# Dense chunks a group ahead, a shorter tail, and one-hot constants in PSUM, in a GNN layer

### What does this kernel compute?

```python
h = jnp.maximum(_layernorm(x, axis=-1), 0.0)
# _L0_gnn_ref(h, edge_attr, edge_index, ...):
src, dst = edge_index
msg = jnp.concatenate([h[src], edge_attr], axis=-1)      # (400000, 80)
msg = jax.nn.gelu(msg @ W1 + b1) @ W2 + b2
agg = jax.ops.segment_sum(msg, dst, num_segments=12500)
h2 = jnp.concatenate([h, agg], axis=-1) @ W3 + b3
mu, var = mean(h2), mean((h2 - mu) ** 2)                 # over the 64 features
h2 = (h2 - mu) * jax.lax.rsqrt(var + LN_EPS) * ln_scale + ln_bias
out = x + jax.nn.gelu(h2) + h
```

### What does the change do?

- The constants `iota`, `lane_key` and a column holding the window's width 64 are copied once to PSUM bank 4, and VectorE's comparisons and the shift of `dst` read them there. No other work uses this bank in the groups.
- The tables of `src` and of the edges are split on the host into those of gathered chunks (main) and of the others (side). 564 chunks are gathered and 51 are dense.
- A dense chunk's bursts run one group ahead of its consumption, which comes in place 2 of the next group. Fourteen plain chunks (`PRE`) now come ahead of the groups instead of fifteen after them; the last ten of them hold the first dense chunk's bursts. The last dense chunk is consumed as the last chunk of all.
- The next burst's one-hots are built ahead of the wait for the gathered rows, and each tile's dense product has a PSUM place of its own in three banks. The table's copy is laid out feature by feature.
- The tail: `r` is stored to the output early, `q` is brought back in blocks during `PRE` (the last one after the last burst), updates come in units of ten nodes, VectorE does all of the scale and shift, and GpSimd adds the result to the output with accumulating DMAs.

```diff
-UNIT = 4
-UNITS = 5
+UNIT = 10
+UNITS = 2
+UPDS = 3
-PLAIN = 3
+TURN = 2
...
-        ps_edge = [bank(0), bank(5), bank(6)]
-        ps_seg = bank(1)
+        ps_edge = [bank(0), bank(1), bank(2)]
+        ps_seg = bank(3)
+        ps_iota, ps_lane_key, ps_width = bank(4)[:, 0:W], bank(4)[:, W:W + A1], bank(4)[:, W + A1:W + A1 + 1]
-        ps_dense = [bank(4), bank(7)]
-        ps_upd = [bank(2 + u) for u in range(UNITS)]
+        ps_dense = [bank(5), bank(6), bank(5), bank(6), bank(7)]
+        ps_upd = [bank(b, 2) for b in (0, 2, 5)]
...
# SyncE
-                sp.dma_start(r_dram[lo:hi, :], xr[lo:hi, :]).then_inc(r_stored, 16)
+                sp.dma_start(out_v[lo:hi, :], xr[lo:hi, :]).then_inc(r_stored, 16)
...
-            for lo, hi in parts:
-                sp.dma_start(hq[lo:hi, :], q_dram[lo:hi, :]).then_inc(reloaded, 16)
-                sp.dma_start(xr[lo:hi, :], r_dram[lo:hi, :]).then_inc(reloaded, 16)
+            for j in range(PRE):
...
+                if j % 2 == 0 and j // 2 < FB - 1:
+                    load_q(j // 2, q_back)
...
+            sp.wait_ge(burst_done, STEPS * DENSE)
+            load_q(FB - 1, last_q_back)
...
# GpSimd
-            for i in range(FB - 2):
-                shift(i)
-            for i in range(FB - 1):
-                residual(i)
+            pool.wait_ge(r_stored, 32)
+            for i in range(FB):
                 pool.wait_ge(gelu_ready, i + 1)
+                nc.gpsimd.dma_start(out_v[:, final_cols(i)], y_blk[i], accum_op=ALU.add).then_inc(out_stored, 16)
...
# ScalarE
+            nc.scalar.copy(ps_iota, iota[:]).then_inc(tables_copied, 1)
+            nc.scalar.copy(ps_lane_key, lane_key[:]).then_inc(tables_copied, 1)
+            nc.scalar.copy(ps_width, width[:]).then_inc(tables_copied, 1)
...
# TensorE
+            def super_round(s, last=False):
+                end = load_first(super_chunk(s, 0))
+                for p in range(SUPER):
+                    d = step_at(p)
+                    if p + 1 == TURN:
+                        dense_edge_part(s, super_place(TURN))
...
+                    if d is not None:
+                        burst(s + 1, d)
+                    windows(super_place(p), super_chunk(s, p), first, end)
...
# VectorE
-            iota_t = iota[:].rearrange("p (a w) -> p a w", a=1).broadcast_to([P, T, W])
+            iota_t = ps_iota.rearrange("p (a w) -> p a w", a=1).broadcast_to([P, T, W])
...
-                nc.vector.tensor_scalar(rel_c, rel_c, -float(W), None, ALU.add).then_inc(rel_moved, 1)
+                nc.vector.tensor_tensor(rel_c, rel_c, ps_width.broadcast_to([P, T]), ALU.subtract).then_inc(rel_moved, 1)
...
-                    lane_key[:, lo:hi].rearrange("p (a e) -> p a e", e=1).broadcast_to([P, hi - lo, P]),
+                    ps_lane_key[:, lo:hi].rearrange("p (a e) -> p a e", e=1).broadcast_to([P, hi - lo, P]),
                     ALU.is_equal).then_inc(lane_hot_ready, 1)
...
-                        if d < STEPS - 1:
-                            argument(2 * s + (RAW + (d + 1) // SLOTS), (d + 1) % SLOTS, c + 1)
-                            lane_one_hot(STEPS * s + d + 1, (d + 1) % 2, (d + 1) // 2)
-                        if d >= 2 and d % 2 == 0:
-                            pick(s, d // 2 - 1)
+                    if d is None:
+                        make_mask(s + 1)
+                    elif d < STEPS - 1:
+                        lane_one_hot(s + 1, d + 1)
...
+                    if d == 0:
+                        pick(s, T - 1)
+                    elif d is not None and d % 2 == 0:
+                        pick(s + 1, d // 2 - 1)
...
+                    if p + 1 == TURN:
+                        dense_argument(s, c + 1, super_place(TURN))
+                    elif p + 1 < SUPER:
+                        super_argument(s, step_at(p + 1), c + 1, super_place(p + 1))
...
                     move(rel_c, first)
+                    if last and p + 1 == SUPER:
+                        pick(s + 1, T - 1)
+                        dense_argument(s + 1, FINAL, 0)
                     add_window(base, 0, first)
```

More of the change, by code:

```diff
@@ L58, in gnn_layer @@
     STEPS = 2 * SLOTS
[L59 to L62, removed]
+    SUPER = STEPS + 1
+    DENSE = SIDES - RAW
+    S = DENSE - 1
+    PRE0 = MIX * RAW
+    PRE = MAINS - SLOTS * RAW - STEPS * S
+    SUPER0 = PRE0 + PRE
+    MAIN0 = SLOTS * RAW + PRE
+    FINAL = NCH - 1
     LANE = A1 * G
@@ L73, in gnn_layer @@
     SHIFT = W.bit_length() - 1
[L74 removed]
+    assert SUPER0 + SUPER * S == FINAL and PRE >= STEPS and PRE % 2 == 0 and RAW == NB and NJ % (2 * BJ) == 0 and NJ % FJ == 0
     assert QS <= 8 and NCH <= 2 * BANK and PADDED >= N and G * H == BANK and HALVES[-1][1] == A1
@@ L177, in gnn_layer @@
         q_blk = h_blk[0:NP, 1, :]
+        y_blk = [raw[0:NP, 0:FJ * H], raw[0:NP, FJ * H:2 * FJ * H], big[0:NP, 0:FJ * H],
+                 h_blk[0:NP].rearrange("p s n -> p (s n)"), region[0:NP, 0:FJ * H]]
         RAW_PAIRS = [(q, min(2 * H, (T - 2 * q) * H)) for q in range((T + 1) // 2)]
@@ L286, in mixed_chunk, with super_chunk, super_main, ring @@
             return i * MIX + k
[L288 to L292, removed]
+        def super_chunk(s, p):
+            return s * SUPER + SUPER0 + p
+        def super_main(s, d):
+            return s * STEPS + MAIN0 + d
+        def ring(n):
+            return n % SLOTS
+        def step_at(p):
+            return None if p == TURN else p - (p > TURN)
+        def super_place(p):
+            return 2 if p == SUPER - 1 else p % 2
+        def wait_for(engine, semaphore, value):
+            if not isinstance(value, int) or value > 0:
+                engine.wait_ge(semaphore, value)
+        KEY_PARTS = [(0, (T - 1) * P), ((T - 1) * P, T * P)]
         def place(k):
@@ L354, in load_stage, with load_key, next_key, load_q @@
                 sp.dma_start(stage[:, 0:n * G * H], lanes_v[:, group_cols(g, n)]).then_inc(stage_landed, 16)
-            def load_key(c):
-                sp.dma_start(key, src_row[bass.ds(c, 1), :].broadcast_to([P, T * P])).then_inc(key_landed, 16)
+            def load_key(b, part):
+                lo, hi = KEY_PARTS[part]
+                sp.dma_start(key[:, lo:hi],
+                             side_row[bass.ds(b, 1), lo:hi].broadcast_to([P, hi - lo])).then_inc(key_landed[part], 16)
+            def next_key(b, d):
+                if d in (2 * T - 3, STEPS - 1):
+                    sp.wait_ge(lane_hot_ready, b * STEPS + d + 1)
+                    load_key(b + 1, d == STEPS - 1)
+            def load_q(i, landed):
+                for lo, hi in parts:
+                    sp.dma_start(y_blk[i][lo:hi, :], q_dram[lo:hi, final_cols(i)]).then_inc(landed, 16)
             def mixed_round(i, build=0, last=False):
                 for k in range(SLOTS):
-                    c = mixed_chunk(i, k)
-                    refill(c, k, MIX)
+                    refill(i * SLOTS + k, k, mixed_chunk(i, k))
                     if k == 2:
@@ L373, in mixed_round @@
                     load_stage(2 * i + 2, build)
-                refill(mixed_chunk(i, SLOTS), SLOTS, STEPS + 1 if last else MIX)
+                refill_side(i, mixed_chunk(i, SLOTS))
             sp.wait_ge(pad_zero, 1)
@@ L390, in _ @@
             sp.wait_ge(lane_ready, BUILDS + 1)
-            load_key(step_chunk(0, STEPS))
+            for part in range(2):
+                load_key(0, part)
             with sp.Fori(BUILDS + 1, RAW - 1) as i:
@@ L394, in _ @@
             mixed_round(RAW - 1, last=True)
[L396 to L405, removed]
-            for lo, hi in parts:
-                sp.dma_start(hq[lo:hi, :], q_dram[lo:hi, :]).then_inc(reloaded, 16)
-                sp.dma_start(xr[lo:hi, :], r_dram[lo:hi, :]).then_inc(reloaded, 16)
[L409 to L421, removed]
+            sp.wait_ge(raw_turned, RAW)
+            for j in range(PRE):
+                n = SLOTS * RAW + j
+                refill(n, ring(n), PRE0 + j)
+                if j >= PRE - STEPS:
+                    next_key(0, j - (PRE - STEPS))
+                if j % 2 == 0 and j // 2 < FB - 1:
[4 more added lines that the diff above has]
+                    if d is None:
+                        refill_side(s + RAW, super_chunk(s, p))
+                        continue
+                    if not last or d < SLOTS:
+                        refill(super_main(s, d), ring(MAIN0 + d), super_chunk(s, p))
+                    if not last:
+                        next_key(s + 1, d)
+            with sp.Fori(0, S - 1) as s:
+                super_round(s)
+            super_round(S - 1, last=True)
+            sp.wait_ge(burst_done, STEPS * DENSE)
+            load_q(FB - 1, last_q_back)
         @block.gpsimd
@@ L458, in _ @@
             pool.wait_ge(table_stored, 16 * 2 * NB)
-            with pool.Fori(0, ROUNDS) as i:
-                for k in range(SLOTS):
[L462 to L468, removed]
@@ L485, in _, with gather @@
-            for i in range(FB - 2):
```

(186 more changed lines are left out.)

277 lines of the change are left out of this document (126 added, 151 removed).

### What did one profiled run look like?

The page is one execution under the profiler, slowest core; times in us unless marked ns, Lnnn a source line. Parts: engine busy times, 40 slices in busy tenths (PEclk is TensorE's granted clock), DMA queues, the critical chain, the costliest instruction groups (busy, mean ns, idle before and its releaser), DMA issues.

```text
span 3817.2 us, 66793 instructions
## 1 busy us (share of the span) xinstructions
PE 3221.1 (84%) x17506; PEld 1745.2 (46%) x17807; DVE 1817.9 (48%) x3794; ACT 486.6 (13%) x1288; POOL 2875.3 (75%) x2901
## 2 busy tenths in 40 slices
PE   2665798989989898989898989898998989898945
PEld 2444454444444444444444444444444444444425
DVE  5432454454444445444444444544444454444425
ACT  3321111111111111111111111111111111111112
POOL 7777777777777777777777777777777777777763
PEclk8555899999999999999999999999999999999965
DMA  7222111111111111111111111111111111111151
GB/s 206 71 67 57 41 36 40 37 40 36 40 36 39 38 36 40 36 40 36 40 36 40 37 40 36 40 36 40 36 40 36 36 40 36 40 36 40 36 100 39
DMA packets 170273, 174.89 MB, mean 46 GB/s; under 512 B 59368, under 2 KB 109576, under 8 KB 169374
## 3 DMA queue, kind: packets, MB, share of 16 engines
q0 software_dynamic: 92000, 94.39, 13.0%
q1 hardware_dynamic: 78005, 78.24, 7.6%
HBM read 156.18 MB, written 16.21 MB: 45 GB/s over the span
## 4 chain that ended last, share of the span: by engine, by line
POOL 40%; PE 25%; issue 18%; DVE 6%; DMA 5%; DVEq 2%; ACT 2%; POOLq 1%; SPq 0%; ACTq 0%
POOL rows L465 40%; PE psum L743 17%; DMA rows<-table,idx 4%; PE psum L724 4%; PE psum L688 3%; DVEq L955 2%; DVE rows L1024 1%; PE psum L803 1%; DVE region L993 1%; DVE region L1017 1%; DVE rows L931 1%; ACT msg L554 1%; DVE rows L1030 1%; ACT msg L597 1%; DMA raw<-in_x,src_all 0%
## 5 line engine op out<-in xcount | busy, mean ns | idle before, releaser
L465 POOL DMA_INDIRECT rows<-table,idx x2825 | 2795.4, 990 | 868.7 <-issue 844.3
L743 PE MATMUL psum<-region 128*128 128x512 bf16 x9450 | 2238.3, 392 | 102.2 <-DVE region L993 82.5
L743 PEld LDWEIGHTS psum<-region 128*128 128x128 bf16 x9750 | 969.1, 101 | 1379.0 <-issue 310.2
L724 PE MATMUL psum<-hot,msg 128*65 128x64 f32 x6250 | 521.3, 236 | 338.4 <-ACT msg L597 183.4
L724 PEld LDWEIGHTS psum<-hot,msg 128*65 128x65 f32 x6250 | 499.1, 150 | 511.0 <-DVE hot L935 408.1
L931 DVE TENSOR_TENSOR rows<-rows,psum 128x320 f32<-128x320 f32 x565 | 273.7, 484 | 756.3 <-DMA rows<-table,idx 752.6
L935 DVE TENSOR_TENSOR hot<-dst_all,iota 128x320 f32<-128x320 f32 x625 | 308.4, 493 | 674.4 <-issue 674.4
L554 ACT ACTIVATE msg<-rows 128x320 f32<-128x320 f32 x565 | 266.1, 471 | 2688.5 <-DVE rows L931 2688.4
L688 PE MATMUL psum<-w_edge,edge 81*128 81x320 f32 x1130 | 495.5, 524 | 44.0 <-issue 30.6
L993 DVE TENSOR_TENSOR region<-region,lane_key 128x896 bf16<-128x896 int32 x501 | 510.9, 1020 | 1.2
L949 DVE TENSOR_TENSOR sums_all<-sums_all,psum 65x64 f32 x625 | 134.4, 215 | 398.7 <-PE psum L724 394.7
(11 more groups left out here) (112 smaller groups left out, 496.5 us busy)
## 6 DMA issues: line engine op xcount, KB each, us to landing
rows<-table,idx POOLq DMA_INDIRECT x2825
edge<-in_edge_t SPq DMA_DIRECT2D x626, 40.0 KB
region<-in_src_row SPq DMA_DIRECT2D x51, 320.0 KB
hT_dram<-hT SPq DMA_DIRECT2D x10, 312.5 KB
hT<-hT_dram SPq DMA_DIRECT2D x10, 312.5 KB
region<-table SPq DMA_DIRECT2D x6, 512.0 KB, 3.9
region<-in_x SPq DMA_DIRECT2D x5, 600.0 KB
table<-sums_all SPq DMA_DIRECT2D x10, 300.0 KB
```

The source lines that it names most:

```text
L465: nc.gpsimd.indirect_dma_start(out=rows[:, k, t * H:(t + 1) * H], out_offset=None, in_=table[0:N, :], in_offset=bass.IndirectOffsetOnAxis( ...
L724: last = nc.tensor.matmul(ps_seg[0:H + 1, 0:W], msg[:, place(k), t, :], hot[:, t, :], start=(t == 0), stop=(t == T - 1))
L743: last = nc.tensor.matmul(ps_dense[t % 2][:, 0:G * H], lane_hot[half][:, a - lo, :], lanes[:, a, piece, :], start=(a == 0 and piece == 0), ...
```

### What were the times without the change?

| | before |
|---|---|
| median of 3 runs | 3819.84 us (3818.52 to 3821.63) |
| profiled execution, its own time | 3818.97 us |
| span in the profile | 3817.2 us |
| mean granted TensorE clock | 0.893 |
| TensorE matmul (PE) busy | 3221.1 us (84%) |
| GpSimd (POOL) busy | 2875.3 us (75%) |
| VectorE (DVE) busy | 1817.9 us (48%) |
| ScalarE (ACT) busy | 486.6 us (13%) |
| chain that ended last, largest shares | POOL 40%, PE 25%, issue 18% |

### Faster or slower?

Change in run time: -3.3%.

The changed kernel took 3695.02 us, median of 4 runs (3692.89 to 3695.99), against 3819.18 us for the kernel before beside it: a ratio of 0.9674, 95% interval 0.9657 to 0.9691. It is 124 us faster; 138 us had been forecast.

What follows compares the result with a forecast made beforehand. GpSimd's gathers were taken to set the pace in the groups, with TensorE the next limit. The terms -126 - 6 - 6 + 7 - 7 = -138 us gave 3682 us, between 3662 and 3730 us.

Steps and rivals of the forecast that it cites:

- GpSimd sets the pace, and the two-source operations hold it: In the groups: VectorE operations with two SBUF sources stretch gathers from 0.94 us free to a mean of 990 ns.
- All of the extra goes but about 4 us: Table gathers: of 130 us over 0.944 us each, raw chunks and the key's shift keep perhaps 4 us; -126 us.
- Five gathers fewer, and no stall of GpSimd on the reload of `q` and `r`: Gathers and plain rounds: five gathers fewer give 6 us, and the reload that stalled GpSimd goes, another 6 us.
- The last dense chunk is consumed behind the last gather: Between last gather and updates: its last burst, pick, GELU and window come behind the last gather, 7 us more.
- The end: The 27 us behind the updates: GpSimd's additions, which slow VectorE's, go and an accumulating store comes; 7 us less.
- TensorE keeps up with a gather every 1.25 us: In the groups: TensorE, the next limit, busy 58 us per group, fits beside 50 free gathers taking 62.3 us.

### Why was the prediction right, and what was mis-sized?

The main cause of the 124 us is that VectorE's comparisons (the one-hots of the destinations and of the bursts) no longer have two SBUF sources. A gather on GpSimd that starts inside such an operation is held: it ends 0.82 us behind the operation's end, where a free one takes 0.94 us in all. Before, 505 of 2,825 gathers started inside one of the two one-hots (more than 0.12 us ahead of its end), and they carried 124 of the 135 us by which the gathers were longer than 0.94 us each. After, 471 start inside them and not one is held. With the constants moved to PSUM in the kernel before, and nothing else changed but the bank of one dense product, the time was 3699 us; with all of the change it was 3695 us, and with all of it but the constants 3896 us.

- **GpSimd sets the pace, and the two-source operations hold it: right.** It was read from two pairs of timeline rows, one gather held and one free under VectorE. With only `iota` back in SBUF the time rose by 30 us, to 3725 us, and the gathers that start inside that one operation took 30 us longer. The Trainium skill's page "SBUF — State Buffer", section "SBUF: two separate sides", says that VectorE and GpSimd share a port pair, that a VectorE operation with two SBUF inputs takes it for the whole instruction, and that a GpSimd operation that reads SBUF is then blocked; the gathers read their row numbers from there. The traces agree: 432 of 505 starts inside a two-source operation were held before, and, in the kernel before with the constants in PSUM, 6 of 594.
- **All of the extra goes but about 4 us: mis-sized by 11 us.** The forecast was -126 us; the gathers' time over 0.94 us each fell by 114.8 us, from 134.9 to 20.1 us. What was overlooked is in the mixed stage: the changed layout of the table's copy makes VectorE's two subtractions of the build, which kept two SBUF sources, step through the fp32 side at 64 elements a step. They take 1.9 us in place of 1.23 us, and the gathers that start inside them lose 12.5 us in place of 2.9 us. With the old layout what the gathers of the first 400 us take over 0.94 us each fell from 16.0 to 6.7 us, and the time to 3689 us. No run here separates the other 2 us of the miss.
- **Five gathers fewer, and no stall of GpSimd on the reload of `q` and `r`: right.** Five gathers at 1.245 us are 6.2 us, against 6 us forecast; the stall, 8.0 us before, is gone, against 6 us forecast.
- **The last dense chunk is consumed behind the last gather: right in kind.** From the last gather to the updates it is 4.2 us more, against 7 us forecast.
- **The end: mis-sized by 6 us.** The scale and shift of the last block fell from 4.09 and 4.05 us to 1.5 us each, as GpSimd no longer adds beside them; but the last store, 4.6 us from the last operation to the end before, now takes 12.4 us from its issue to the end. The saving was forecast as 7 us and came to 1 us. With plain stores in place of accumulating ones it was 10.4 us, so accumulation is 2 us of the 8; the cause of the other 6 us stayed open.
- **TensorE keeps up with a gather every 1.25 us: right, and not for the reason given.** The prediction leaned on the bursts' (the dense chunks' matmuls) no longer waiting for gathered rows. In the kernel before with PSUM constants they keep that wait, and TensorE also waits 3.7 us a group for the dense chunk's message at a mean granted clock of 0.94, and yet GpSimd issues a gather every 1.25 us (640 in 800 us, against 642 in the changed kernel at 0.98). The new order wasn't needed for it.

With PSUM constants the rest of the change gives no more than 4 us (3695 against 3699 us), as it gains and loses: fewer gathers, no stall and a shorter end are 15 us less, the slower subtractions and the later updates 14 us more. Without PSUM constants the same rest costs 75 us (3896 against 3821 us), for the new order puts the one-hots where a gather starts near their beginning: 0.31 us into the bursts' one-hots in place of 0.60 to 0.69 us. With the one-hots put back behind the addition to the gathered rows, constants still in SBUF, it was 3795 us. That this part could lose so much alone was not foreseen; it was hidden, since the other part takes away what it makes worse.

### What carries over to other kernels?

Where GpSimd issues gathers back to back, look for gathers longer than the shortest one, and at which VectorE operation each of them starts in. If it has two SBUF sources, try one of them in PSUM: here one small constant moved to a bank that nothing else used at the time freed the gathers at no cost to VectorE (487 ns in place of 493, 1,014 in place of 1,020). Before reordering VectorE's work beside such gathers, take the hold away first: with it in place, the phase of the operations against the gathers moved the time by 100 us with the same work done.

### What did the runs show of the hardware?

- The hold depends on when the gather starts and little else: in the kernel before and in both kernels with all constants in SBUF, the held gathers ended 0.81 to 0.82 us behind the one-hot's end. A gather that began 0.04 us into a 0.95 us one-hot took 1.74 us, one 0.83 us into a 1.08 us one took 1.07 us; one that was already running when a one-hot began was not longer (0.94 us).
- Two sources are not the only way to hold a gather: the shift of a burst's key, an int32 operation of 128x512 (0.42 us) with one source, read and written in SBUF, held 20 gathers in the changed kernel with the old layout, 2.8 us in all, and each of them ended 0.81 to 0.82 us behind its end.
- A strided walk costs VectorE: the subtraction of 128x1024 took 1.23 us in order and 1.91 us with a step of 64 fp32 elements through `stage` (the bf16 side is in order in both), while the pick's reduction, whose stride the same layout took away, fell from 1,028 to 686 ns. The Trainium skill's page "SBUF — State Buffer", section "Door 1: The DMA port swizzle", says that an access to SBUF that crosses to a new 16-byte line pays a penalty; the traces agree, with 0.68 us more for the subtraction and 342 ns less for the reduction.
- GpSimd's own element-wise work slowed VectorE's in turn, in the kernel before's end:

```profile
3801.43 6.96 POOL L482 TENSOR_TENSOR region<-region 125x1280 f32<-125x1280 f32 x2 [5.75 <-ACT region L608]
3801.57 4.09 DVE L1136 TENSOR_TENSOR region<-region,scale_row 125x1280 f32<-125x1280 f32 x1
```

The same operation takes 1.49 us in the changed kernel, where GpSimd has nothing to add.
